# A gated attention and mixture-of-experts block: separate weight fetches, SiLU on ScalarE, a table in three pieces, a reordered start and end

**Trace summary.** How to read it: one execution, slowest core, us unless ns; L and a number is a source line. 1 busy time by engine, 2 the same in 40 slices (tenths; PEclk the granted TensorE clock), 3 DMA queues, 4 the chain that set the end, 5 groups by cost and what they waited for, 6 DMA issues and landing times.

```text
span 486.8 us, 10388 instructions
## 1 busy us (share of the span) xinstructions
PE 432.6 (89%) x3281; PEld 322.3 (66%) x3281; DVE 392.2 (81%) x1232; ACT 265.2 (54%) x534; POOL 256.9 (53%) x354
## 2 busy tenths in 40 slices
PE   6599989899898999999776989999999889899960
PEld 4267767677676767776543757666667878788730
DVE  7479888999999898997969677787878878788671
ACT  2778797878878797757531334333343434344410
POOL 5565363768776858875456000544547444434154
PEclk9589999999999999999998999999999999999995
DMA  6039996314040302110012712565557787772384
GB/s 211 1 150 367 400 406 249 114 52 123 26 135 14 125 1 102 72 43 30 20 41 62 261 49 76 166 211 175 196 188 241 246 270 274 263 234 106 112 267 151
DMA packets 35591, 75.85 MB, mean 156 GB/s; under 512 B 5264, under 2 KB 19856, under 8 KB 35536
## 3 DMA queue, kind: packets, MB, share of 16 engines
q1 hardware_dynamic: 30336, 65.36, 39.4%
q0 software_dynamic: 4480, 9.48, 5.7%
q10 hardware_dynamic: 720, 0.34, 0.3%
HBM read 42.83 MB, written 32.33 MB: 154 GB/s over the span
## 4 chain that ended last, share of the span: by engine, by line
PE 48%; DVE 18%; issue 18%; POOL 8%; ACT 3%; DMA 3%; SPq 1%; POOLq 0%; ACTq 0%; DVEq 0%
PE bank L1468 13%; PE bank L1483 8%; PE bank L1349 7%; POOL yscr L676 5%; PE bank L1373 4%; DVE mx L982 3%; PE bank L1360 3%; PE bank L1286 2%; PE bank L1351 2%; PE bank L1305 1%; POOL x L683 1%; DVE prob L986 1%; PE bank L1405 1%; PE bank L1444 1%; PE bank L1496 1%
## 5 line engine op out<-in xcount | busy, mean ns | idle before, releaser
L676 POOL DMA_INDIRECT yscr<-yrow,goes x76 | 72.7, 957 | 116.8 <-DVE yrow L1212 101.9
L1468 PE MATMUL bank<-jhi,wbuf 128*128 128x256 f32 (+1 forms) x336 | 101.7, 358 | 7.8 <-DMA wdbuf<-in_wd 5.4
L1192 DVE SCALAR_TENSOR_TENSOR tg<-tg,bank 128x512 f32<-128x512 f32 (+3 forms) x108 | 59.0, 547 | 37.3 <-ACT tg L838 35.5
L838 ACT ACTIVATE tg<-bank 128x512 f32<-128x512 f32 (+3 forms) x108 | 52.9, 490 | 56.7 <-PE bank L1468 52.5
L1349 PE MATMUL bank<-kquad,qexp 128*128 128x256 f32 x256 | 75.2, 389 | 0.7 <-DVE prob L986 0.7
L667 POOL DMA_INDIRECT xscr<-xrow,rows_to x64 | 63.3, 989 | 21.3 <-issue 15.3
L1468 PEld LDWEIGHTS bank<-jhi,wbuf 128*128 128x128 f32 x336 | 57.0, 179 | 19.2 <-issue 8.8
L1198 DVE TENSOR_TENSOR hg<-tg,bank 128x512 f32<-128x512 f32 (+3 forms) x108 | 59.7, 553 | 3.7
L1349 PEld LDWEIGHTS bank<-kquad,qexp 128*128 128x128 f32 x256 | 41.2, 195 | 24.8 <-issue 16.9
L844 ACT COPY ysb<-bank 128x512 f32<-128x512 f32 (+1 forms) x36 | 17.3, 480 | 72.8 <-PE bank L1483 72.8
L1468 PE MATMUL bank<-jlo,wbuf 128*128 128x256 f32 (+1 forms) x168 | 54.1, 322 | 0.0
(11 more groups left out here) (215 smaller groups left out, 838.4 us busy)
## 6 DMA issues: line engine op xcount, KB each, us to landing
wbuf<-wscr SPq DMA_DIRECT2D x28, 704.0 KB, 4.2
xscr<-xrow SPq DMA_DIRECT2D x28, 548.0 KB, 8.0
wdbuf<-in_wd SPq DMA_DIRECT2D x28, 192.0 KB, 4.3
wscr<-wbuf SPq DMA_DIRECT2D x7, 704.0 KB, 4.7
kquad<-yscr SPq DMA_DIRECT2D x16, 256.0 KB, 3.7
raw<-in_wraw SPq DMA_DIRECT2D x8, 352.0 KB, 6.9
xbuf<-xscr SPq DMA_DIRECT2D x10, 274.0 KB, 3.8
xbuf<-xscr SPq DMA_DIRECT2D x18, 137.0 KB, 3.5
```

The source lines that it names most:

```text
L676: gp.indirect_dma_start(out=yscr, out_offset=bass.IndirectOffsetOnAxis(ap=goes[:, r:r + 1].bitcast(U32), axis=0), in_=yrow[:, j % NYR, k], ...
L838: act.activation(tg[0:w, n % 2, 0:f], bank[n % 2][0:w, 0:f], ACT.Tanh, scale=0.5).then_inc(t_ok, 1)
L1192: dve.scalar_tensor_tensor(ag[0:w, n % 2, 0:f], tg[0:w, n % 2, 0:f], 1.0, bank[n % 2][0:w, 0:f], ALU.add, ALU.mult).then_inc(a_ok, 1)
L1468: last = pe.matmul(bank[bk_][0:w, 0:width(i)], wt[:, off + o:off + o + w], xx[:, i % NXS, 0:width(i)], start=k == 0, stop=k == 2)
```

**Old kernel.**

- time, median of 3: 489.46 us (488.29 to 490.61)
- the profiled execution: 488.55 us, span 486.8 us, mean granted clock 0.963
- TensorE matmuls busy: 432.6 us (89%)
- VectorE: 392.2 us (81%)
- ScalarE: 265.2 us (54%)
- GpSimd: 256.9 us (53%)

**Reference program.**

```python
def attention(queries, keys, values):             # per sequence and head
    q, k, v = queries @ Wq + bq, keys @ Wk + bk, values @ Wv + bv
    idx = top_k(norm(q), L // 2)                  # the 32 longest queries of 64
    q, k, v = q[idx], k[idx], v[idx]
    out = zeros; out[idx] = softmax(q @ k.T / sqrt(8)) @ v
    return out @ Wo + bo

def ffn(x):
    probs = softmax(x @ wr.T + rb)
    scores, idx = top_k(probs, 2); scores /= scores.sum(-1)
    out = expert(x, sg, su, sd)                   # shared; expert = (silu(x@g.T) * (x@u.T)) @ d.T
    for e in range(7):
        out += weight_of(e) * expert(x, rg[e], ru[e], rd[e])
    return out

x = x + tanh(g_xattn) * attention(layernorm(x), ctx, ctx)
x = x + tanh(g_ffn) * ffn(layernorm(x))
```

**Modification.**

- Gate and up weights of a tile (704 KB) and down weights (192 KB) have semaphores of their own. The fetch of gate and up waits for the last up product that read the buffer, that of down for the down product, and the two stand apart in SyncE's list. The first three gate and up fetches start at table entry 18, not 25.
- ScalarE computes SiLU from the gate's bank; it was a tanh, and VectorE added one and multiplied. So each chunk has one VectorE operation where it had two.
- The table stands in three pieces at three steps, with slots between them; the count's matmul comes after the step's slot, and places come ahead of expert weights.
- First group: ScalarE runs an exponential on one element first; keys are copied before queries; VectorE normalises and copies the transposed tokens; half of the pick table is made by ScalarE; the selection's transpose comes after the first scores; TensorE gets filler matmuls. Some steps of the second group move too.
- End: all eight groups' routed rows have buffers of their own, fetched without waiting; VectorE makes the last five additions, GpSimd the first three.

```diff
-STATS_AT, NORM_AT, KEYS_AT, ... = -16, -10, (-9, -8), ...
+STATS_AT, NORM_AT, KEYS_AT, ... = -16, -10, (-7, -6), ...
-TOP_AT, HALF_AT, CHOSEN_AT, SELT_AT, QMASK_AT, ... = -4, (-4, -3), -3, -2, -1, ...
+TOP_AT, HALF_AT, CHOSEN_AT, SELT_AT, QMASK_AT, ... = -4, (-4, -3), -3, -1, 0, ...
+KEYS_OWN, STATS_OWN, SELT_OWN, QMASK_OWN, NORM_OWN = {0: -9, 1: 1}, {1: -6}, {0: 0}, {0: 1}, {1: -5}
+KEYS_COPY_OWN = ({0: -9, 1: 1}, {0: -9, 1: 2})
...
# SyncE
-            def load_weights(j):
+            def load_inner(j):
+                if j >= NWB:
+                    sp.wait_ge(u_ps, 3 * (NFRONT + j - NWB) + 3)
+                sp.dma_start(wbuf[:, j % NWB].bitcast(F32),
+                             wscr[bass.ds(row_of_weights(j), P), :]).then_inc(w_in[j % NWB], 16)
+            def load_outer(j):
                 if j >= NWB:
                     sp.wait_ge(y_ps, NFRONT + j - NWB + 1)
...
+                sp.dma_start(wdbuf[:, j % NWB],
+                             wd[bass.ds(row_of_weights(j) + P, P), :]).then_inc(wd_got[j % NWB], 16)
...
+            sp.wait_ge(tab_ok, WTAB)
+            for j in range(NWB):
+                load_inner(j)
             sp.wait_ge(tab_ok, TAB)
-            load_weights(0)
             sp.wait_ge(scattered, 16 * 2 * NT * NG)
             load_rows(0)
+            load_outer(0)
             for j in range(1, NXB):
                 load_rows(j)
-                load_weights(j)
+                load_outer(j)
             for j in range(NXB, NJ):
                 load_rows(j)
-                load_weights(j)
+                if j > NXB:
+                    load_outer(j - 1)
+                load_inner(j)
+            load_outer(NJ - 1)
...
-            for u in range(NYB):
+            for u in range(NG):
                 load_back(u)
             for u in range(NG):
                 store(u)
-                if u + NYB < NG:
-                    load_back(u + NYB)
...
# ScalarE
+            def first_use():
+                act.wait_ge(c_warm, 1)
+                act.activation(unused[:], ones[:, 0:1], ACT.Exp)
...
-                act.activation(tg[...], bank[n % 2][...], ACT.Tanh, scale=0.5).then_inc(t_ok, 1)
+                act.activation(tg[...], bank[n % 2][...], ACT.Silu).then_inc(t_ok, 1)
...
# VectorE
+            def norm_at_once():
+                dve.wait_ge(shift_ok, 1)
+                for m in range(NT):
+                    i = dve.tensor_scalar(xn[:, m], xg[:, 0, m], rstd[:, m:m + 1], shift[:, m:m + 1], ALU.mult, ALU.add)
+                i.then_inc(xn_ok, 1)
...
             def hidden(n):
                 dve.wait_ge(t_ok, n + 1)
-                dve.scalar_tensor_tensor(ag[...], tg[...], 1.0, bank[n % 2][...], ALU.add, ALU.mult).then_inc(a_ok, 1)
-                dve.wait_ge(a_ok, n + 1)
                 dve.wait_ge(u_ps, n + 1)
...
-                dve.tensor_tensor(hg[...], ag[...], bank[2 + n % 2][...], ALU.mult).then_inc(h_ok, 1)
+                dve.tensor_tensor(hg[...], tg[...], bank[2 + n % 2][...], ALU.mult).then_inc(h_ok, 1)
...
+            def add_at_end(u):
+                dve.wait_ge(both_ok, u + 1)
+                dve.wait_ge(fin_ok, u + 1)
+                dve.tensor_tensor(fin[:, u], fin[:, u], back[u][:, 0], ALU.add).then_inc(end_ok, 1)
...
                 for g in router_at(t, PLACE_AT, LAST_PLACE_AT):
+                    places(g)
                     expert_weights(g)
-                    places(g)
-                    if g == NG - 1:
-                        table()
...
+                if t == LAST + 1:
+                    table_of_experts()
+                if t == LAST + 2:
+                    table_of_tiles()
+                if t == LAST + 3:
+                    table_of_rows()
                 for k in slots_at(t - 1):
                     slot(k)
...
# TensorE
+            def keep_warm(n):
+                for _ in range(n):
+                    pe.matmul(bank[2][:, 0:P], ones[:], ones[:], start=True, stop=True)
...
+                if t == LENGTH_AT:
+                    keep_warm(16)
...
-                if t == LAST:
-                    counts()
                 if t == SLOT_AT - 1:
                     job_transposes(0)
                 for k in slots_at(t):
                     slot(k)
+                if t == LAST:
+                    counts()
```

More of the change, by code:

```diff
@@ L30 @@
 NYR = 3
-NYB = 4
 VW = DK + 1
@@ L58 @@
 NWARM = 40
+NQUICK = 4
 NPT = 4
 assert U % 8 == 0 and U // 8 == 4
-STATS_AT, NORM_AT, KEYS_AT, XT_AT, QUERY_AT, VALUE_AT, LENGTH_AT = -16, -10, (-9, -8), -7, -6, -5, -5
-TOP_AT, HALF_AT, CHOSEN_AT, SELT_AT, QMASK_AT, EXPAND_AT, BIAS_AT = -4, (-4, -3), -3, -2, -1, -3, -8
+STATS_AT, NORM_AT, KEYS_AT, XT_AT, QUERY_AT, VALUE_AT, LENGTH_AT = -16, -10, (-7, -6), -7, -6, -5, -5
+TOP_AT, HALF_AT, CHOSEN_AT, SELT_AT, QMASK_AT, EXPAND_AT, BIAS_AT = -4, (-4, -3), -3, -1, 0, -3, -8
 SHIFT_AFTER, CONTEXT_AFTER, CN_AFTER, CT_AFTER, PROJECT_AFTER = 1, 3, 4, 5, 6
 VAR2_AT, XN2_AT, XT2_AT, LOGIT_AT, LGT_AT, PICK_AT, RANK_AT, PLACE_AT, SCATTER_AT = 13, 14, 15, 16, 17, 18, 19, 22, 23
+KEYS_OWN, STATS_OWN, SELT_OWN, QMASK_OWN, NORM_OWN = {0: -9, 1: 1}, {1: -6}, {0: 0}, {0: 1}, {1: -5}
+KEYS_COPY_OWN = ({0: -9, 1: 1}, {0: -9, 1: 2})
 LAST_PICK_AT, LAST_RANK_AT, LAST_PLACE_AT = 17, 18, 18
@@ L113, in gated_block @@
         picked = sb("picked", [P, GB, 4])
+        unused = sb("unused", [P, 1])
         quadmask = sb("quadmask", [P, 4])
@@ L141, in gated_block @@
         tgate = sb("tgate", [P, 2])
-        htg = sb("htg", [P, 1])
+        htg = tgate[:, 1:2]
         wr_sb = sb("wr_sb", [P, 8])
@@ L247, in gated_block @@
         tg = sb("tg", [P, 2, GT])
-        ag = tg
         hg = sb("hg", [P, HS, GT])
-        back = kquad[:].rearrange("p g j t -> p (g j t)").rearrange("p (s k m d) -> p s k m d", s=NYB, k=2, m=NT)
+        back = [space.rearrange("p (s k m d) -> p s k m d", k=2, m=NT, d=D)[:, i]
+                for space, n in ((kquad[:].rearrange("p g j t -> p (g j t)"), 4),
+                                 (probT[:].rearrange("p s t -> p (s t)"), 2),
+                                 (vblk[:].rearrange("p g n x v -> p (g n x v)")[:, 0:2 * 2 * NT * D], 2))
+                for i in range(n)]
         ysb = sb("ysb", [P, 2, GT])
@@ L268, in gated_block @@
         w_in = [sem(f"w_in{k}") for k in range(NWB)]
+        wd_got = [sem(f"wd_got{k}") for k in range(NWB)]
         xb_in = [sem(f"xb_in{k}") for k in range(NXB)]
@@ L273, in gated_block @@
         put = [sem(f"put{k}") for k in range(NYR)]
-        back_in = [sem(f"back_in{k}") for k in range(NYB)]
+        back_in = [sem(f"back_in{u}") for u in range(NG)]
         c_ident = sem("c_ident")
@@ L281, in gated_block @@
         c_quad = sem("c_quad")
+        c_quick = sem("c_quick")
         c_route = sem("c_route")
@@ L373, in gated_block @@
         all_ok = sem("all_ok")
+        end_ok = sem("end_ok")
         c_tok = sem("c_tok")
@@ L380, in gated_block, with groups_at @@
         clear_v = xscr.rearrange("(p k g m) c -> p k g m c", p=P, k=NCLEAR, g=2)
[L381 to L386, removed]
+        WTAB, TAB = 18, 25
+        def groups_at(t, at, own={}):
+            return [g for g in range(NG) if own.get(g, GB * g + at) == t]
         def router_at(t, at, last_at):
@@ L452, in store @@
             def store(u):
-                sp.wait_ge(all_ok, u + 1)
+                if u in BACK_AT.values():
+                    sp.wait_ge(all_ok, u + 1)
+                else:
+                    sp.wait_ge(end_ok, u - len(BACK_AT) + 1)
                 sp.dma_start(out_v[:, u * NT:(u + 1) * NT, :], fin[:, u]).then_inc(stored, 16)
             def load_back(u):
-                if u >= NYB:
-                    sp.wait_ge(all_ok, u - NYB + 1)
                 for k in range(2):
-                    sp.dma_start(back[:, u % NYB, k],
+                    sp.dma_start(back[u][:, k],
                                  yscr[k * N + u * GT:k * N + (u + 1) * GT, :].rearrange("(p m) d -> p m d", m=NT)
-                                 ).then_inc(back_in[u % NYB], 16)
+                                 ).then_inc(back_in[u], 16)
             def clear(k):
@@ L492, in _, with row_of_weights @@
                         clear(k)
-            def load_weights(j):
+            def row_of_weights(j):
+                return sp.value_load(w_at[0:1, j:j + 1], min_val=0, max_val=(E - 1) * P)
+            def load_inner(j):
[4 more added lines that the diff above has]
+            def load_outer(j):
                 if j >= NWB:
                     sp.wait_ge(y_ps, NFRONT + j - NWB + 1)
[L497 to L500, removed]
+                sp.dma_start(wdbuf[:, j % NWB],
+                             wd[bass.ds(row_of_weights(j) + P, P), :]).then_inc(wd_got[j % NWB], 16)
             def load_rows(j):
@@ L551, in second_slots @@
             def second_slots():
+                gp.wait_ge(xn_ok, 1)
                 gp.memset(kquad[:, 1], 0.0).then_inc(c_second, 1)
@@ L632, in chosen @@
                 src = rest[:, 3]
```

(126 more changed lines are left out.)

5 lines of the change are left out of this document (removed).

**Forecast.** Between start, handover and end TensorE was taken as nearly always busy, with its work unchanged. The gains of 7, 7, 5 and 3 us sum to 22 us: 489.5 - 22 = 467.5 us, range 457 to 480 us.

**Effect.** The kernel now needs 6.0% less time.

The changed kernel takes 460.2 us (median of 4, 459.23 to 460.53) beside 489.93 us for the kernel before: ratio 0.9398, 95% interval 0.9358 to 0.9439, so 29.7 us less. The profiled execution has a span of 458.8 us against 486.8 us, and a mean granted TensorE clock of 0.984 of full speed against 0.963.

The account below looks back on a forecast made before the run.

Parts of the forecast that it names:

- start: Up to the first scores: table load first, keys copied during normalising, scores before the selection's transpose; 7 us less.
- handover: From attention to feed-forward jobs: table in three pieces, one VectorE pass per chunk fewer, shorter TensorE waits; 7 us less.
- tiles: TensorE's waits for a tile's weights: gate and up fetched after the buffer's last up product, before down; 5 us less.
- end: Rows' way back: all rows fetched at once, five additions on VectorE, 4 MB still to move; 3 us less.
- The strongest way to slower: ScalarE, 36 jobs: two 1.28 us table loads per job, 92 us; half reaching TensorE gives 513.5 us; slower 0.05.

**Why the prediction was right on the whole and wrong in its terms.**

The forecast was 467.5 us, from four terms that sum to 22 us; the kernel took 460.2 us, 29.7 us less than before. The direction and the range held. The terms were these, against the span between landmarks in the two traces (28.0 us between the two profiled executions). The group jobs run tokens through the shared expert; the first gate product of the first group job ends the start, the first gate product of a tile ends the handover, the last one ends the tiles.

| term | forecast | measured |
|---|---|---|
| start, up to the first shared gate product | 7 | 1.8 |
| handover, from there to the first tile | 7 | 8.7 |
| tiles | 5 | 11.6 |
| end | 3 | 5.9 |

That the sum came as near as it did is partly luck: the start was put 5.2 us too high, the other three terms 11.2 us too low.

**Main cause: the earlier fetch of gate and up weights.** It is the largest part, 11.6 of 28.0 us, and the term most underrated. With the three weights of a tile fetched together again, and everything else left as changed, the kernel took 472.2 us and the tiles 159.8 us against 147.8 us, which is as good as the 159.4 us of the kernel before. With only the one wait moved back, from the last up product to the down product, the kernel took 469.7 us and the tiles 156.7 us, so this wait alone is worth 8.9 us. A small tile's fetch was issued every 4.54 us before (from 367.72 to 422.25 us, 12 tiles) and every 3.88 us after (from 362.33 to 408.83 us). There are three buffers, so a tile's fetch waits for the tile three places earlier; if it waits for that tile's down product, it starts too late to land before TensorE needs it: with that one wait moved back TensorE waited 4.2 us for gate and up weights, in six waits. The fetch itself got slower, 5.7 us at the median from issue to landing against 4.2 us, and TensorE still has no wait for it.

**The step that failed there** was to price the tiles at 5 us, by one line of waits, TensorE's 5.4 us for the weights; they gave 11.6 us. In the 18 small tiles before (362 to 445.3 us) TensorE was busy 75.7 us with 514 matmuls and idle 7.6 us; after (352 to 423.2 us) it was busy 71.2 us with 510, without a gap, and the granted clock was 1.00 in both. So 4.5 us of the loss stood inside the busy time, where no wait names it. The Trainium skill, page Perfetto Trace Analysis, section Tensor Engine Instruction (MATMUL, LD_WEIGHTS), says that the end of a matmul in a profile is estimated from its size and not observed; the two busy times for nearly the same matmuls fit that, but no run here shows that it is the reason. A better estimate was at hand in the trace of the kernel before: the pace of one small tile, 4.54 us, against its work where TensorE ran through, 3.88 us (three times 0.71 us for six gate and up products, 1.31 us for the down products, twice 0.22 us for transposes). Over 18 small tiles that gives 12 us.

**SiLU on ScalarE**, which saves VectorE a pass per chunk, was counted with the handover, rightly; among the tiles it is worth little. With the tanh and the second VectorE pass put back the kernel took 466.9 us: 4.5 us more in the handover, where TensorE waited 7.5 us for hidden products (VectorE's product of the activated gate with up) against 2.5 us, and 2.2 us among the tiles, where VectorE at 89% busy nearly kept up. With the weights fetched together and SiLU in place, the tiles had no gain at all: 159.8 against 159.4 us.

**The handover** came out near its term, 8.7 against 7 us. With the table in one piece and the count and places in their old order the kernel took 466.6 us, and the handover 5.9 us more, with TensorE waiting 3.5 us at a stretch for the hidden product behind the table. The two costs, 4.5 and 5.9 us, sum to more than 8.7: each is larger while the other is in place. The forecast went by waits alone and left out what a long wait did to TensorE's clock. The handover in the windows of the two traces, before and after (busy us and instructions of TensorE, weight loads, VectorE, ScalarE, GpSimd; clock; DMA share; GB/s):

```profile
232.10:285.90 53.80, 42.83 (x177) 28.20 (x177) 41.60 (x145) 17.54 (x34) 19.72 (x27) 0.94 0.28 92
230.30:275.40 45.10, 40.15 (x176) 26.11 (x177) 31.62 (x130) 20.99 (x37) 20.24 (x27) 1.00 0.33 107
```

TensorE's idle time fell by 6.0 us, and its busy time by 2.7 us with the same work. Before, TensorE stood idle for 2.9 and for 4.0 us, and behind these two waits the granted clock was 0.50, the lower of its two levels (1.2 GHz), from 257 to 259.5 and from 267 to 270 us; after, it was 1.00 throughout.

**The start** was wrong. One row was misread: the product at 22.81 us, taken for the first scores, is the key product of the second group; the first scores began at 24.6 us and the 2.05 us were not theirs. (The second group's key product takes 1.10 us after the change, at a granted clock of 1.00; its 2.05 us were at 0.50. Whether the filler matmuls did that was not tried.) The gain up to the first scores was nearly as large as forecast, 6.2 us (24.6 to 18.4), and 7.3 us up to the first softmax (27.02 to 19.68). But it is not kept: 3.0 us are left at the fourth softmax (32.75 to 29.80), 3.9 at the ninth, the second group's first (47.48 to 43.56), and 1.8 at the first shared gate product. The step that failed is the silent one, that what the first group gains stays to the end. In the changed kernel VectorE's fourth softmax stood behind constants that waited 2.06 us for GpSimd's masks. With these constants two steps later the fourth softmax came 4.7 us earlier, the ninth no earlier, and the kernel took 460.8 us, no gain. That run does not settle where the gain goes, since SyncE fetches the fourth group's tokens only after one of these constants: the fetch came 3.5 us later there, and VectorE waited 1.78 us for it just ahead of the ninth softmax. What keeps the start's gain from lasting stays open. Later the attention traded one wait for another: 8.0 us for the selection (5.1 and 2.9) became 7.7 us for the copies of keys, which stand two steps later in ScalarE's list, and 3.5 us for the exponentials. That trade is read from the waits; no run tried it.

**The end** was wrong by its reason. It was put at 3 us because 4 MB have to move. With the old end put back the kernel took 466.4 us and the stretch 5.9 us more, but the last store was done only 2.1 us later; the other 3.8 us are GpSimd's closing drain of 7.60 us, which started with its last addition and ended after the stores. It was in the trace of the kernel before, from 479.0 to 486.6 us, with the last of the eight additions at 479.0 us (not ended by 478.39 us, as the forecast had it), and after SyncE had seen the last store done at 482.6 us:

```profile
L98 POOLq DRAIN  x1: 7603/7603/7603, 479.0 to 479.0; - x1
...
L98 SPq COMPARE_BRANCH  x1: 41/41/41, 482.6 to 482.6; - x1
```

**The strongest way to slower** was that ScalarE would load a table twice in each of the 36 jobs, 92 us. It did not come. SiLU needs a load after the exponential and the exponential one after SiLU, but none stands between SiLU and the copies: after the change there are four loads of 1283 ns, three of them around the last experts' exponentials in the handover, and none among the tiles. The loads in the view by line, first before, then after:

```profile
L739 ACT ACT_TABLE_LOAD x1 | 1.3, 1283 | 7.8 <-POOL shift L593 7.8
```

```profile
L878 ACT ACT_TABLE_LOAD x2 | 2.6, 1283 | 0.0
L758 ACT ACT_TABLE_LOAD x1 | 1.3, 1283 | 3.2 <-issue 3.2
L870 ACT ACT_TABLE_LOAD x1 | 1.3, 1283 | 0.0
```

Line 878 is SiLU, 870 the experts' exponential. The Trainium skill, page ScalarE: Activation LUTs, section Table sets: the hidden batching unit, says that cheap functions such as copies stand in every set, and that exponential and tanh share one; the trace agrees, with one load before and none between SiLU and a copy after. Its section What ACT_TABLE_LOAD costs puts a load at about 1283 ns and a switch, with a DRAIN behind the load, at about 2.66 us. The loads here took 1283 ns, but no drain shows: SiLU starts at 232.56 us, right behind a load that starts at 231.27 us, so a switch cost 1.28 us.

**What to carry to other kernels.**

Price a stretch that repeats by its pace against its work, and not by the lines of waits alone: here a ring of buffers that is refilled too late costs 12 us over 18 small tiles, and the waits that carry its name came to 5.4 us. A long wait can cost more than its length: look at the granted clock behind it. Release a buffer for its next fetch at the last instruction that reads it, and split a fetch whose parts are freed at different times. A gain in the first of several groups has to be followed to the next groups before it is counted, and at the end one looks at which queue closes last, not only at the last store.

**What had not been expected of the hardware.**

GpSimd's closing drain took 7.60 us in all eight kernels here (7602 to 7610 ns), against 0.61 to 0.95 us on TensorE, VectorE and ScalarE. Behind waits of 2.9 and 4.0 us TensorE's granted clock was 0.50 for a time in the handover of the kernel before, where the same work kept TensorE busy 2.7 us longer than after the change. A fetch of 704 KB took 1.5 us longer to land at the median while the DMA engines were busier (share 0.79 before from 390 to 420 us, 0.92 after from 380 to 400 us), and the kernel was faster for all that.
